# Linear attention: the feature map of queries and keys from the exponential of the negative part, with units in four banks

## What was changed

ScalarE first makes relu(-u) from the bank, into SBUF, and then exp(-relu(-u)) from SBUF, which is exp(min(u, 0)). VectorE makes max(u + 1, that), and reads u from the bank itself. A unit's bank is therefore held until VectorE has read it. Units go round in four banks: the two of before and the two of the scores (`sc0`, `sc1`). The semaphores that counted the banks are replaced by one for full units and one for ScalarE's steps. The semaphore of the early expert's second weight is joined with that of x.

```diff
+        def unit_bank(u):
+            return (pj[0], pj[1], sc[0], sc[1])[u % 4]
...
                 def project(c, s, units, first):
                     pe.wait_ge(xT_lo_done, c + 1)
                     for u in units:
-                        k, j = u % 2, u // 2
...
-                        if not first or j:
-                            pe.wait_ge(pj_free[k], pj_use(c, k, j))
+                        if u >= 4:
+                            pe.wait_ge(qk_done, c * 2 * NM + u - 3)
+                        elif not first:
+                            if u < 2:
+                                pe.wait_ge(pj_free[u], pj_use(c, u, 4))
+                            else:
+                                pe.wait_ge(sc_free[u - 2], c * B)
                         for d in range(KD):
-                            mm = product(pj[k][:, :], [part[:, d, cols] for part in w],
+                            mm = product(unit_bank(u)[:, :], [part[:, d, cols] for part in w],
                                          [part[:, d, :] for part in x_cut[s]], d)
-                        mm.then_inc(pj_full[k], 1)
+                        mm.then_inc(unit_full, 1)
...
-                        act.wait_ge(pj_full[k], pj_use(c, k, j) + 1)
-                        if not first or j:
+                        act.wait_ge(unit_full, n + 1)
+                        if n >= 2:
                             act.wait_ge(qk_done, n - 1)
-                        nc.scalar.activation(expu[:, k, :], pj[k][:, :], ACT.Exp)
-                        nc.scalar.activation(plus_one[:, k, :], pj[k][:, :], ACT.Identity,
-                                             bias=1.0).then_inc(pj_free[k], 1)
+                        nc.scalar.activation(minus[:, k, :], unit_bank(u)[:, :], ACT.Relu,
+                                             scale=-1.0).then_inc(act_step, 1)
+                        act.wait_ge(act_step, act_use(c, u) - 1)
+                        nc.scalar.activation(expu[:, k, :], minus[:, k, :], ACT.Exp, scale=-1.0).then_inc(act_step, 1)
...
-                        dve.wait_ge(pj_free[k], pj_use(c, k, j) + 1)
+                        dve.wait_ge(act_step, act_use(c, u))
...
-                        nc.vector.scalar_tensor_tensor(out=qk[:, u, :], in0=expu[:, k, :], scalar=1.0,
-                                                       in1=plus_one[:, k, :], op0=ALU.min,
+                        nc.vector.scalar_tensor_tensor(out=qk[:, u, :], in0=unit_bank(u)[:, :], scalar=1.0,
+                                                       in1=expu[:, u % 2, :], op0=ALU.add,
                                                        op1=ALU.max).then_inc(qk_done, 1)
```

More of the change, by code:

```diff
@@ L375, in stage_linear_attention @@
         x_cut = [[sb(f"xT{part}{s}", [P, KD, B * P], F32R) for part in ("_hi", "_lo")] for s in range(2)]
-        plus_one = sb("plus_one", [P, 2, B * P])
+        minus = sb("minus", [P, 2, B * P])
         expu = sb("expu", [P, 2, B * P])
@@ L434, in stage_linear_attention @@
         st_full, st_free = sem("st_full"), sem("st_free")
-        qk_done, tanh_done = sem("qk_done"), sem("tanh_done")
+        qk_done, act_step = sem("qk_done"), sem("act_step")
         qdec_done, state_step = sem("qdec_done"), sem("state_step")
@@ L441, in stage_linear_attention @@
         begun = sem("begun")
-        early_down_in = sem("early_down_in")
+        unit_full = sem("unit_full")
         early_y_full, early_y_free, early_stored = sem("early_y_full"), sem("early_y_free"), sem("early_stored")
@@ L454, in pj_use, with act_use, gate_use @@
             if c == 0:
-                return j
+                return j - 4
             if k == 0:
-                return 8 + 11 * (c - 1) + (j - 5 if c == NC else j)
+                return 4 + 7 * (c - 1) + (j - 5 if c == NC else j - 4)
             if c == 1:
-                return 8 + (j - 1 if j > 5 else j)
-            return 18 + 11 * (c - 2) + (j - 5 if c == NC else j)
+                return 4 + (j - 5 if j > 5 else j - 4)
+            return 10 + 7 * (c - 2) + (j - 5 if c == NC else j - 4)
+        def unit_bank(u):
+            return (pj[0], pj[1], sc[0], sc[1])[u % 4]
+        def act_use(c, u):
+            return c * (4 * NM + B) + 2 * u + 2
+        def gate_use(c, b):
+            return c * (4 * NM + B) + 4 * NM + b + 1
         def output_use(c, b):
@@ L515, in load_early @@
                     weight = sp.value_load(early_weight[0:1, 0:1], min_val=0, max_val=(NE - 1) * P)
-                    for k in range(2):
-                        sp.wait_ge(pj_full[k], pj_use(NC - 1, k, NM - 1) + 1)
+                    sp.wait_ge(unit_full, NC * 2 * NM)
                     sp.wait_ge(xT_in, (NC - 1) * 16)
@@ L526, in load_early @@
                     sp.wait_ge(pj_full[0], vg_use(NC - 1, 0, B - 1) + 1)
+                    sp.wait_ge(x_in, (NC - 1) * 16)
                     sp.dma_start(g.early_down[:, :, :], g.downT[bass.ds(weight, P), :].rearrange(
-                        "p (m n) -> p m n", m=NMF)).then_inc(early_down_in, 16)
+                        "p (m n) -> p m n", m=NMF)).then_inc(x_in, 16)
                     sp.wait_ge(sent, (NC - 2) * 32 * B)
@@ L535, in load_early @@
                     sp.wait_ge(qdec_done, NC * NM)
-                    sp.wait_ge(x_in, (NC - 1) * 16)
                     sp.dma_start(early_xs[:, :, :], g.dispatch[bass.ds(row, EARLY * P), :].rearrange(
@@ L554, in project @@
                     for u in units:
-                        k, j = u % 2, u // 2
                         w = g.w_cut[u // NM]
                         cols = slice((u % NM) * P, (u % NM + 1) * P)
-                        if not first or j:
-                            pe.wait_ge(pj_free[k], pj_use(c, k, j))
+                        if u >= 4:
[5 more added lines that the diff above has]
+                                pe.wait_ge(sc_free[u - 2], c * B)
                         for d in range(KD):
-                            mm = product(pj[k][:, :], [part[:, d, cols] for part in w],
+                            mm = product(unit_bank(u)[:, :], [part[:, d, cols] for part in w],
                                          [part[:, d, :] for part in x_cut[s]], d)
-                        mm.then_inc(pj_full[k], 1)
+                        mm.then_inc(unit_full, 1)
                 def project_vg(c, s, b):
                     for k, w in enumerate(g.w_cut[2:]):
-                        pe.wait_ge(pj_free[k], vg_use(c, k, b))
+                        if b == 0:
+                            pe.wait_ge(qk_done, c * 2 * NM + 5 + k)
+                        if c or b:
+                            pe.wait_ge(pj_free[k], vg_use(c, k, b))
                         for d in range(KD):
@@ L573, in turn_early @@
                 def turn_early():
-                    pe.wait_ge(x_in, NC * 16)
+                    pe.wait_ge(x_in, (NC + 1) * 16)
                     for d in range(KD):
@@ L601, in down_early @@
                     if half == 0:
-                        pe.wait_ge(early_down_in, 16)
                         if t == 0:
@@ L800, in project @@
                     for u in range(2 * NM):
-                        k, j = u % 2, u // 2
-                        n = c * 2 * NM + u
-                        act.wait_ge(pj_full[k], pj_use(c, k, j) + 1)
-                        if not first or j:
+                        k, n = u % 2, c * 2 * NM + u
+                        act.wait_ge(unit_full, n + 1)
+                        if n >= 2:
                             act.wait_ge(qk_done, n - 1)
-                        nc.scalar.activation(expu[:, k, :], pj[k][:, :], ACT.Exp)
-                        nc.scalar.activation(plus_one[:, k, :], pj[k][:, :], ACT.Identity,
-                                             bias=1.0).then_inc(pj_free[k], 1)
+                        nc.scalar.activation(minus[:, k, :], unit_bank(u)[:, :], ACT.Relu,
+                                             scale=-1.0).then_inc(act_step, 1)
+                        act.wait_ge(act_step, act_use(c, u) - 1)
+                        nc.scalar.activation(expu[:, k, :], minus[:, k, :], ACT.Exp, scale=-1.0).then_inc(act_step, 1)
                 def project_vg(c, b, first):
@@ L818, in project_vg @@
                     nc.scalar.activation(gate_t[:, b % 2, :], gate_t[:, b % 2, :], ACT.Tanh,
-                                         scale=0.5).then_inc(tanh_done, 1)
+                                         scale=0.5).then_inc(act_step, 1)
                 def output(c):
@@ L846, in cut_x @@
                     if c >= 2:
-                        act.wait_ge(tanh_done, c * B - B)
+                        act.wait_ge(act_step, gate_use(c - 2, B - 1))
                     nc.scalar.copy(x_cut[s][0][:, :, :], xT[:, :, :]).then_inc(xT_hi_done, 1)
@@ L1006, in apply_gate @@
                 def apply_gate(c, b):
-                    dve.wait_ge(tanh_done, c * B + b + 1)
+                    dve.wait_ge(act_step, gate_use(c, b))
```

(4 more changed lines are left out.)

## The computation

```python
def _phi(u):
    return jax.nn.elu(u) + 1.0
q = _phi((x @ W_Q.T).reshape(b, t, H, DK))
k = _phi((x @ W_K.T).reshape(b, t, H, DK))
v = (x @ W_V.T).reshape(b, t, H, DK)
...
S = g4 * S + jnp.einsum('bhi,bhj->bhij', kt, vt)
z = g3 * z + kt
num = jnp.einsum('bhij,bhi->bhj', S, qt)
den = jnp.sum(z * qt, axis=-1, keepdims=True) + EPS
...
gate = jax.nn.sigmoid(x @ W_g_w.T + W_g_b).reshape(b, t, H, DK)
y = (outputs * gate).reshape(b, t, H * DK)
```

## The kernel as it stood

| | |
|---|---|
| median of three runs | 1915.84 us (1915.55 to 1916.8) |
| the profiled execution's time | 1916.11 us |
| its span | 1914.0 us |
| TensorE matmul busy | 1748.8 us (91%) |
| VectorE busy | 1365.7 us (71%) |
| ScalarE busy | 813.7 us (43%) |
| GpSimd busy | 1109.8 us (58%) |

### Its profile

The page is one execution under the profiler, slowest core; times in us unless marked ns, Lnnn a source line. Parts: engine busy times, 40 slices in busy tenths (PEclk is TensorE's granted clock), DMA queues, the critical chain, the costliest instruction groups (busy, mean ns, idle before and its releaser), DMA issues. The chain is left out here.

```text
span 1914.0 us, 31389 instructions
## 1 busy us (share of the span) xinstructions
PE 1748.8 (91%) x11050; PEld 1473.1 (77%) x11050; DVE 1365.7 (71%) x2912; ACT 813.7 (43%) x1361; POOL 1109.8 (58%) x877
## 2 busy tenths in 40 slices
PE   4999999999949999999999997698888886999997
PEld 3888888888949999999999997584555555666665
DVE  4676677767526666666666632859999999888884
ACT  4332333322236666666666511453444343343433
POOL 2444544553458898898898710102444443888886
PEclk9999999999969999999999999799999998999999
DMA  3001100113265656656656692410000000000000
GB/s 122 12 23 45 34 29 29 45 34 109 73 214 191 222 189 202 214 194 205 206 200 208 221 367 94 152 45 1 1 1 1 1 0 1 1 13 22 11 23 22
DMA packets 53567, 180.66 MB, mean 94 GB/s; under 512 B 7414, under 2 KB 27510, under 8 KB 38358
## 3 DMA queue, kind: packets, MB, share of 16 engines
q1 hardware_dynamic: 46982, 161.49, 25.5%
q0 software_dynamic: 6480, 17.83, 2.5%
HBM read 155.96 MB, written 24.42 MB: 94 GB/s over the span
## 5 line engine op out<-in xcount | busy, mean ns | idle before, releaser
L1737 POOL TENSOR_TENSOR up_lo<-up_raw,up_hi 128x1024 fp32r<-128x1024 f32 x120 | 284.0, 2395 | 9.7 <-ACT up_hi L1544 9.7
L1676 DVE SCALAR_TENSOR_TENSOR silu<-tanh,gate_ps 128x512 f32<-128x512 f32 x120 | 82.5, 687 | 132.7 <-ACT tanh L1590 132.7
L1454 PE MATMUL up_ps<-x_hi,up_hi 128*128 128x256 f32 x480 | 142.1, 296 | 9.2 <-DVE h_lo L1629 6.8
L1454 PE MATMUL gate_ps<-x_hi,up_hi 128*128 128x256 f32 x480 | 135.7, 283 | 7.0 <-issue 7.0
L2432 PE MATMUL out_ps<-v,keptT 128*128 128x256 f32 x512 | 124.6, 399 | 16.4 <-ACT keptT L2553 16.4
L1744 POOL TENSOR_TENSOR down_lo<-down_raw,down_hi 128x2048 fp32r<-128x2048 f32 x30 | 138.6, 4620 | 0.7
L1472 PE MATMUL y_ps<-down_hi,h_hi 128*128 128x256 f32 x480 | 138.5, 289 | 0.0
L1544 ACT CAST up_hi<-up_raw 128x1024 fp32r<-128x1024 f32 x120 | 127.0, 1060 | 25.1 <-DMA up_raw<-in_gupT 25.1
L1476 PE MATMUL y_ps<-down_hi,h_lo 128*128 128x256 f32 x480 | 135.6, 283 | 0.0
L1457 PE MATMUL up_ps<-x_hi,up_lo 128*128 128x256 f32 x480 | 135.6, 282 | 0.0
L1474 PE MATMUL y_ps<-down_lo,h_hi 128*128 128x256 f32 x480 | 135.4, 282 | 0.0
(11 more groups left out here) (398 smaller groups left out, 5308.0 us busy)
## 6 DMA issues: line engine op xcount, KB each, us to landing
up_raw<-in_gupT SPq DMA_DIRECT2D x66, 1024.0 KB, 5.5
down_raw<-in_downT SPq DMA_DIRECT2D x33, 1024.0 KB, 4.9
y_back<-by_token SPq DMA_DIRECT2D x8, 1024.0 KB, 5.4
xs<-dispatch SPq DMA_DIRECT2D x30, 260.0 KB, 2.8
up_one<-in_gupT SPq DMA_DIRECT2D x6, 1024.0 KB, 7.5
xT<-in_xT SPq DMA_DIRECT2D x8, 512.0 KB, 3.6
xin<-in_x SPq DMA_DIRECT2D x8, 512.0 KB, 3.6
up_two<-in_gupT SPq DMA_DIRECT2D x4, 1024.0 KB, 7.7
```

Source lines behind the costliest of these rows:

```text
L1454: nc.tensor.matmul(out, up_hi[:, m, cols], x_hi[:, d, :], start=(d == 0), stop=False)
L1737: nc.gpsimd.tensor_tensor(up_lo[:, tiles, :], up_raw[:, n * G * PIECE:(n + 1) * G * PIECE].rearrange("p (m n) -> p m n", m=G), up_hi[:, ti ...
```

## On the chip

Faster: a run takes 0.74% less time than it did.

The kernel with the change takes 1901.18 us (median of four runs, 1900.69 to 1904.34) against 1915.69 us for the kernel before in the same session: 14.5 us less, a ratio of 0.9926 with a 95% interval of 0.991 to 0.9942. The profiled execution took 1900.69 us, and its span is 1898.6 us.

A forecast was written before the change was run, and what follows sets the result against it. TensorE, busy engine of the linear attention, was held by bank waits in query and key projection. Seven chunks at 2.1 us plus about 2.5 in chunk 0 made 17 us, less 1 for returning waits: 1900 us, range 1894 to 1907.

The forecast's parts named there:

- Two loops hold TensorE: Query and key projection: two banks await ScalarE's two reads, and ScalarE stands 0.62 us before each pair for VectorE's last maximum.
- Unit 6 did not wait: Query and key projection: of 2.2 us of bank waits, 0.88 before unit 4, the rest before units 6, 7 and products behind.
- in this stretch alone: Linear attention: TensorE waits for its banks only where a chunk projects queries and keys, 2.2 us from unit 2 to the turn.
- The maximum falls from 1349 ns to about 0.69 us: VectorE's maximum: 1349 ns with both inputs in SBUF, priced at about 0.69 us with one input in PSUM.
- ScalarE's dependent passes: ScalarE, each unit: two passes no longer overlap, 0.60 + 0.60 us and a short wait, about 1.25 us, under TensorE's 1.40.
- passes of 2.0 us: Strongest way to end slower: ScalarE's alternating passes cost 2.0 us a unit in eight chunks, for 1935 us; slower had chance 0.03.
- Seven chunks at 2.1 us: Query and key projection: ScalarE ends unit 7 2.1 us earlier in each of seven chunks, and what stands behind moves with it.
- About 2.5 us in chunk 0: First chunk's projection: its units also go through two banks, so it gains about 2.5 us.
- Of the 17 us, 1 us comes back as waits elsewhere: Whole kernel: 1 us taken off the 17 us for waits returning elsewhere, for example where the state or gate holds TensorE.

## Afterwards

### Why the prediction was right

The change saves 14.5 us because TensorE no longer waits for PSUM banks while it projects queries and keys. In seven of eight chunks the stretch from unit 2 of a chunk to the first turn of its keys fell from 13.38 to 11.32 us, which is 2.06 us a chunk and 14.4 us in all. It took two things together: four banks in place of two, and a maximum on VectorE that GpSimd does not slow (688 to 692 ns in place of a mean of 1349). A unit is one 128 x 512 product of queries or keys, and the turn is TensorE's first transpose of the chunk's keys. Measured by that stretch:

| kernel | unit 2 to the turn | time |
|---|---|---|
| before | 13.38 us | 1915.7 to 1916.6 us |
| four banks alone | 12.62 us | 1910.79 us |
| only GpSimd's decay of the queries held back | 12.55 us | 1910.76 us |
| both of these, with the old arithmetic | 11.32 us | 1903.58 us |
| the change: four banks and the new arithmetic | 11.32 us | 1901.18 us |
| the new arithmetic alone, in two banks | 16.2 us in most chunks, with the wait before unit 2 | 1944.46 us |

For four banks alone, the late decay alone and both, seven chunks gain 5.3, 5.8 and 14.4 us by the stretch; the times fell by 5.9, 5.9 and 13.1 us against 1916.64 us for the kernel before in the same session, so stretch and time agree within about 1.4 us.

- **Two loops hold TensorE: a bank is not free until ScalarE has read it twice, and ScalarE waits for VectorE's last maximum.** Right, and shown. Either loop eased alone gives 0.76 or 0.83 us a chunk, both give 2.06, more than the sum: while one holds, it hides part of the other. Two readings beside it were wrong, without weight in the sum. Unit 6 did not wait: it began 1.40 us after unit 5, the very gap that the prediction took as unhindered; the waits stood before units 4 and 7 and the first value's and gate's products. And TensorE does not wait for a bank in this stretch alone: it waits 4.6 us for `av`, before the change and after it.
- **The maximum falls from 1349 ns to about 0.69 us, since one input comes from PSUM.** The size was right (688 to 692 ns), and the reason was half said. The maximum was not slow by its two SBUF inputs as such: with nothing changed but GpSimd's decay held back, the same instruction took 0.69 us. It was slow with two SBUF inputs while GpSimd worked on SBUF, and GpSimd was slowed too (1735 ns for a decay, 1293 with the change). The change leaves GpSimd where it was, and with one input in PSUM VectorE runs at full speed beside it. The Trainium skill, on the page "SBUF — State Buffer", section "Who interferes with whom", says that a VectorE instruction with two SBUF inputs contends with a GpSimd instruction that reads SBUF, and one with at most one SBUF input, outside the two-port modes, does not. This case's trace agrees on both: 1349 against 688 to 692 ns.
- **ScalarE's dependent passes cost an estimated 1.25 us a unit, under TensorE's 1.40.** Right: 0.60 and 0.63 us with 0.03 us between, and a new pair every 1.40 us. The way that could have made the kernel slower, passes of 2.0 us, did not occur.
- **"Seven chunks at 2.1 us."** Right: 2.06 us.
- **"About 2.5 us in chunk 0, whose units also go through two banks."** This term was wrong. Before the change, units 4 to 7 of chunk 0 and its first value and gate took (39.90 - 31.32) / 6 = 1.43 us each, as against 1.40 with four banks. Two banks cost at most 0.03 us a product there, where half of the maxima took 0.69 us (the median was 692 ns) and ScalarE waited for TensorE, not for VectorE. The profile shows the first turn of the keys 0.56 us later with the change, at 40.46 instead of 39.90 us. The first matmuls of the program started at about half the later pace until 29.31 us instead of 27.62, and this point scatters with either number of banks, and the turn with it: with four banks, the old arithmetic and the late decay the half pace ended near 28.8 us and the turn was at 39.99 us, with two banks and the late decay it ended near 29.4 us and the turn was at 40.59.
- **Of the 17 us, 1 us comes back as waits elsewhere.** It did not: TensorE waited 4.6 us for y in the attention both times, and the 13.9 us won by the last chunk were all there when the experts began. So the forecast of 16 us holds 2.5 us that chunk 0 did not give and leaves out 1 us that was kept; the seven chunks alone gave 14.4 us. That these two errors have opposite signs is luck, and part of why 1900 us came so near 1901.18.

Two things stay open. One is the 0.6 to 1.5 us that were won behind the attention: with four banks, the old arithmetic and the late decay the profiled execution was also 13.9 us ahead at the turn of the last chunk, but its span was only 13.0 us shorter (1901.0 us), so this may be scatter of the later stages. The other is whether GpSimd's addition to the state alone makes the first maxima of a chunk long with the old arithmetic, which no run took apart.

### What to carry to other kernels

When an elementwise instruction of VectorE takes twice the time of its neighbours of the same size, look at what GpSimd does in the same microseconds before you blame the instruction: taking one operand straight from PSUM, or moving GpSimd's work by one wait, brought it back here. Reading an operand from PSUM holds its bank longer, so count the bank's whole round (product, passes, last reader) and give the round enough banks in the same change; here the same arithmetic cost 27.8 us with two banks and was part of a gain of 14.5 us with four. And price a stage chunk by chunk: the first chunk, with nothing of the chunk before beside it, had hardly any of the waits of the others.

### What the runs showed of the hardware that was not expected

The slowing goes both ways. While VectorE's maxima, with two SBUF inputs, and GpSimd's decays ran side by side, a maximum took up to 1784 ns in place of 692, and a decay 1735 ns on average in place of 1280 to 1293.

At the start of the program, after 23.6 us without a matmul, TensorE's matmuls of 512 columns began 0.43 us apart and later 0.23 us apart. When the step came differed: 27.62 us in the profile before, 29.31 after. Between the two spacings lies a factor of nearly two, which fits TensorE's two clock levels (1.2 and 2.4 GHz), but that the clock is the cause is not shown: the granted clock reads 1.00, the upper level, on both sides of the step. The same two microseconds in the windows of the kernel before

```profile
28.00:30.00 2.00, 2.00 (x10) 1.50 (x9) 0.59 (x2) 1.08 (x2) 1.29 (x1) 1.00 1.11 337
```

and after the change:

```profile
28.00:30.00 2.00, 2.00 (x7) 1.59 (x6) 0.54 (x1) 0.85 (x2) 1.29 (x1) 1.00 1.12 330
```

Ten matmuls started in the one and seven in the other, at a printed clock of 1.00 and with TensorE busy throughout, so here neither the busy share nor the clock column shows the slower pace; only the spacing does.
